# Attention and experts in 32 units: one run of projections and one run of transposes in units 11 to 30

### What does this kernel compute?

```python
xn = _layernorm(x, axis=-1)
# attention
kv = (xn @ w_kv_down) @ w_kv_up
k, v = kv[..., :HD], kv[..., HD:]            # HD = 16 heads x 64
q = xn @ w_q
att = einsum('bqhd,bkhd->bhqk', q, k) * HEAD_SIZE ** -0.5
att = softmax(where(causal, att, -inf))
y = einsum('bhqk,bkhd->bqhd', att, v).reshape(B, T, HD) @ w_out
# experts
top1 = argmax(xn @ Wg.T)
h = gelu((xhat * s_e + b_e) @ w1 + bb1)      # for each expert e
y_ffn += (top1 == e) * (h @ w2 + bb2)
out = x + y + y_ffn
```

### Which lines change?

In steps 11 to 30 (`joined`) TensorE computes queries, values and keys in one run behind the third score set, then transposes all five banks in one run. The values go to `pt1` and the keys to `by`; the transposes go to `pt0`, `bx`, `pt1`, `pt0`, `bx`. VectorE takes the low queries ahead of the minima of set 2 and copies transposed banks 0, 1 and 2; ScalarE copies 3 and 4, and takes the values and high keys ahead of the exponentials of set 2. The number of operations on TensorE is the same.

```diff
+        def joined(u):
+            return LOGITS[-1] < u < UNITS - 1
+
+        def tb_of(u):
+            return (pt[0], bx, pt[1], pt[0], bx) if joined(u) else (pt[0], pt[1], pt[0], pt[1], by)
+
+        def vbank(u):
+            return pt[1] if joined(u) else by
+
+        def bank_of_keys(u):
+            return by if joined(u) else bx
...
 ScalarE, step(u, k):
+                if joined(u):
+                    exps(u, k, 0, 0)
+                    exps(u, k, 0, 1)
+                    exps(u, k, 1, 0)
+                    high_queries_of(u + 1, 1 - k % 2)
+                    exps(u, k, 1, 1)
+                    values(u + 1, (k + 1) % ROUND)
+                    high_keys(u + 1, 1 - k % 2)
+                    exps(u, k, 2, 0)
+                    exps(u, k, 2, 1)
+                    turned(u - 1, kp, 3)
+                    turned(u - 1, kp, 4)
+                    late(u)
+                    return
...
 VectorE, step(u, k, r):
+                if joined(u):
+                    minima(u, k, 0)
+                    minima(u, k, 1)
+                    inverse(u, i, 0)
+                    keep(u - 2, 2 * (r if k >= 2 else r - 1) + ko % 2, ko // 2)
+                    low_queries_of(u + 1, 1 - i)
+                    minima(u, k, 2)
+                    inverse(u, i, 1)
+                    turned(u - 1, kp, 0)
+                    turned(u - 1, kp, 1)
+                    low_keys(u + 1, 1 - i)
+                    turned(u - 1, kp, 2)
+                    inverse(u, i, 2)
+                    aside(u)
+                    return
...
 TensorE, step(u, k, r):
+                if joined(u):
+                    pe.wait_ge(a_k, u + 1)
+                    pe.wait_ge(a_e, 6 * u - 2)
+                    scores_of(u, k, 0)
+                    pe.wait_ge(a_e, 6 * u)
+                    scores_of(u, k, 1)
+                    pe.wait_ge(a_v, u + 1)
+                    pe.wait_ge(a_c, 2 * (u - 1))
+                    pe.wait_ge(v_c, 3 * (u - 1))
+                    pv(ko)
+                    pe.wait_ge(a_e, 6 * u + 2)
+                    scores_of(u, k, 2)
+                    if kn < 2 and rn > 0:
+                        pe.wait_ge(d_wqk[kn], 16 * rn)
+                    project_q(kn)
+                    if kn == 0:
+                        pe.wait_ge(d_wv, 16 * rn)
+                    project_v(kn, pt[1])
+                    pe.wait_ge(v_n, u - 1)
+                    project_k(kn, by)
+                    pe.wait_ge(g_n, 3 * (u - 1) + 1)
+                    turn(u - 1, kp, 0)
+                    pe.wait_ge(v_q, u + 2)
+                    turn(u - 1, kp, 1)
+                    pe.wait_ge(g_n, 3 * (u - 1) + 2)
+                    pe.wait_ge(a_v, u + 2)
+                    turn(u - 1, kp, 2)
+                    pe.wait_ge(v_c, 3 * (u - 1) + 1)
+                    turn(u - 1, kp, 3)
+                    pe.wait_ge(g_n, 3 * (u - 1) + 3)
+                    pe.wait_ge(v_c, 3 * (u - 1) + 2)
+                    turn(u - 1, kp, 4)
+                    return
```

More of the change, by code:

```diff
@@ L189, in attention_and_experts @@
         TURN_SET = (0, 0, 1, 1, 2)
-        tb_of = (pt[0], pt[1], pt[0], pt[1], by)
+        def joined(u):
[6 more added lines that the diff above has]
+            return by if joined(u) else bx
         ROOTS = ((0, slice(0, TT)), (0, slice(TT, NT)), (1, slice(0, NT)))
@@ L423, in high_keys @@
                 act.wait_ge(s_k, u + 1)
-                nc.scalar.activation(KH[i][:], bx[:], ACT.Copy).then_inc(a_k, 1)
+                nc.scalar.activation(KH[i][:], bank_of_keys(u - 1)[:], ACT.Copy).then_inc(a_k, 1)
             def values(n, k):
@@ L429, in values @@
                 j = TT // 2 * (k % 2)
-                nc.scalar.activation(VS[k // 2 % 2][:, j:j + TT // 2, :], by[:].rearrange("p (t c) -> p t c", c=2 * P),
+                nc.scalar.activation(VS[k // 2 % 2][:, j:j + TT // 2, :],
+                                     vbank(n - 1)[:].rearrange("p (t c) -> p t c", c=2 * P),
                                      ACT.Copy).then_inc(a_v, 1)
@@ L445, in turned @@
                 act.wait_ge(s_t, 5 * u + m + 1)
-                src = tb_of[m]
+                src = tb_of(u + 1)[m]
                 for h, j, c0 in TURNS[m]:
@@ L616, in low_keys @@
                 dve.wait_ge(a_k, u + 1)
-                nc.vector.tensor_tensor(KL[i][:], bx[:], KH[i][:].bitcast(F32), ALU.subtract).then_inc(v_k, 1)
+                nc.vector.tensor_tensor(KL[i][:], bank_of_keys(u - 1)[:], KH[i][:].bitcast(F32), ALU.subtract).then_inc(v_k, 1)
             dve.wait_ge(d_x[0], 16)
@@ L647, in choose, with minima @@
                 nc.vector.tensor_tensor(pick[:], pick[:], tops[1], ALU.is_ge).then_inc(v_pick, 1)
-            def minima(u, k, n):
+            def minima(u, k, n, heads=range(2)):
                 i = k % 2
                 dve.wait_ge(s_st, 3 * u + n + 1)
-                for h in range(2):
+                for h in heads:
                     src = sbank[(3 * k + n) % 2][h]
@@ L870, in project_q, with project_k, project_v @@
                 last.then_inc(s_q, 1)
-            def project_k(k):
+            def project_k(k, dst):
                 c = slice(k // 2 * T, (k // 2 + 1) * T)
                 for n, (w, xx) in enumerate(((2, xh), (3, xh), (2, xl))):
-                    last = mm(bx[:], w_qk[:, k % 2, w, :], xx[:, c], start=n == 0, stop=n == 2)
+                    last = mm(dst[:], w_qk[:, k % 2, w, :], xx[:, c], start=n == 0, stop=n == 2)
                 last.then_inc(s_k, 1)
-            def project_v(k):
+            def project_v(k, dst):
                 for t in range(TT // 2):
@@ L883, in project_v @@
                     for n, (xx, w) in enumerate(((xh, 0), (xh, 1), (xl, 0))):
-                        last = mm(by[:, 2 * P * t:2 * P * (t + 1)].rearrange("p (q c) -> p q c", q=2), xx[:, c],
+                        last = mm(dst[:, 2 * P * t:2 * P * (t + 1)].rearrange("p (q c) -> p q c", q=2), xx[:, c],
                                   w_v[:, :, w, :], start=n == 0, stop=n == 2)
@@ L902, in turn @@
             def turn(u, k, m):
-                i, dst = k % 2, tb_of[m]
+                i, dst = k % 2, tb_of(u + 1)[m]
                 for h, j, c0 in TURNS[m]:
@@ L959, in step @@
                         pe.wait_ge(v_xl, 3)
-                    project_v(kn)
+                    project_v(kn, by)
                     pe.wait_ge(v_q, u + 2)
-                    project_k(kn)
+                    project_k(kn, bx)
                 if turns:
@@ L1008, in _ @@
             pe.wait_ge(v_fold, 2)
-            project_v(0)
+            project_v(0, by)
             pe.wait_ge(v_q, 1)
-            project_k(0)
+            project_k(0, bx)
             columns()
```

### What did one profiled run look like?

The page is one execution under the profiler, slowest core; times in us unless marked ns, Lnnn a source line. Parts: engine busy times, 40 slices in busy tenths (PEclk is TensorE's granted clock), DMA queues, the critical chain, the costliest instruction groups (busy, mean ns, idle before and its releaser), DMA issues.

```text
span 371.3 us, 7561 instructions
## 1 busy us (share of the span) xinstructions
PE 359.3 (97%) x2561; PEld 267.8 (72%) x2561; DVE 310.2 (84%) x1038; ACT 266.4 (72%) x790; POOL 300.8 (81%) x299
## 2 busy tenths in 40 slices
PE   7779999999999999999999999999999999999996
PEld 6447777777778777777777777777777777756774
DVE  4847898888888788999999999999999888839994
ACT  3267777777666677777777777777777888787781
POOL 2199999888889879989999999999999999922541
PEclk9957999999999999999999999999999999999999
DMA  5500000001001000030000000174000000400001
GB/s 164 157 2 1 1 2 3 0 31 56 2 3 14 2 0 3 8 101 2 1 3 1 2 3 28 58 173 84 1 2 2 0 4 0 137 6 2 28 29 56
DMA packets 15177, 10.85 MB, mean 29 GB/s; under 512 B 4194, under 2 KB 12940, under 8 KB 15116
## 3 DMA queue, kind: packets, MB, share of 16 engines
q1 hardware_dynamic: 12980, 9.14, 9.1%
q10 hardware_dynamic: 2160, 1.25, 1.1%
HBM read 6.84 MB, written 1.18 MB: 22 GB/s over the span
## 4 chain that ended last, share of the span: by engine, by line
PE 87%; DVE 7%; ACT 2%; DMA 1%; POOL 1%; issue 1%; DVEq 0%; POOLq 0%
PE by L915 19%; PE s L898 19%; PE pt L906 15%; PE bx L869 7%; PE bx L875 7%; PE by L884 6%; PE by L906 4%; PE pt L1062 2%; PE pt L1068 2%; PE pt L1063 2%; DVE w_later L782 1%; PE s L1025 1%; DMA yT<-in_L_attn_x_dram 1%; PE bx L818 1%; PE bx L837 1%; DVE s L657 1%
## 5 line engine op out<-in xcount | busy, mean ns | idle before, releaser
L345 POOL TENSOR_SCALAR PR<-PR,rden 128x512 f32<-128x512 f32 (+3 forms) x256 | 273.8, 1090 | 24.2 <-DVE rden L669 24.1
L439 ACT ACTIVATE PR<-s,mn 128x512 f32<-128x512 f32 (+3 forms) x256 | 131.9, 527 | 57.2 <-DVE mn L657 57.2
L657 DVE CUSTOM_DVE_ANT_0 s<-s,pos_qk 128x512 f32<-128x512 f32 (+3 forms) x256 | 117.3, 518 | 1.0 <-PE s L898 0.9
L915 PE MATMUL by<-PT,VS 128*64 128x256 f32 (+3 forms) x512 | 76.0, 439 | 0.3 <-issue 0.3
L906 PE MATMUL pt<-ident,PR 128*128 128x128 f32 x512 | 66.7, 273 | 0.4 <-DVE PT L675 0.3
L906 PEld LDWEIGHTS pt<-ident,PR 128*128 128x128 f32 x512 | 59.4, 140 | 10.2 <-issue 1.7
L915 PEld LDWEIGHTS by<-PT,VS 128*64 128x64 f32 x512 | 34.3, 136 | 39.4 <-issue 32.9
L439 ACT ACTIVATION_READ_ACCUMULATOR PR<-s,mn 128x1 f32 x256 | 52.3, 204 | 0.0
L898 PE MATMUL s<-KH,QH 64*128 64x512 f32 (+3 forms) x256 | 47.1, 365 | 0.7 <-ACT KH L424 0.7
L448 ACT ACTIVATE PT<-pt 128x512 f32<-128x512 f32 (+2 forms) x96 | 40.6, 458 | 9.7 <-PE pt L906 9.7
L675 DVE COPY PT<-pt 128x512 f32<-128x512 f32 (+2 forms) x96 | 45.5, 502 | 1.2 <-PE pt L906 1.2
(11 more groups left out here) (178 smaller groups left out, 540.4 us busy)
## 6 DMA issues: line engine op xcount, KB each, us to landing
w_later<-picks_dram SPq DMA_DIRECT2D x32, 64.0 KB, 2.3
w_qk<-w_later SPq DMA_DIRECT2D x6, 256.0 KB, 2.4
PR<-in_L_attn_x_dram SPq DMA_DIRECT2D x4, 256.0 KB, 4.1
yT<-in_L_attn_x_dram ACTq DMA_DIRECT2D x3, 256.0 KB, 4.7
yT<-in_L_attn_w_kv_up_dram SPq DMA_DIRECT2D x2, 384.0 KB, 4.1
w_v<-w_later SPq DMA_DIRECT2D x3, 256.0 KB, 2.5
out_dram<-VS SPq DMA_DIRECT2D x3, 256.0 KB, 2.3
w_later<-in_L_attn_w_out_dram SPq DMA_DIRECT2D x1, 512.0 KB
```

Source lines behind the costliest of these rows:

```text
L345: last = nc.gpsimd.tensor_scalar(rows, rows, rden[i][:, col:col + 1], None, ALU.mult)
L439: last = nc.scalar.activation(PR[i][h][:, ROWS[j]:ROWS[j] + w], src[:, c0:c0 + w], ACT.Exp, scale=-1.0, bias=mn[i][:, col:col + 1], accum_ ...
L657: last = nc.vector.tensor_tensor_reduce(out=src[:, c0:c0 + w], in0=src[:, c0:c0 + w], in1=pos_qk[:, 512 - w:512], scale=1.0, scalar=3.0e38 ...
L915: last = mm(by[h * DH:(h + 1) * DH, j * P:T], VS[s][:, j, i * P + h * DH:i * P + (h + 1) * DH], PT[h][:, j, j * P:T], start=j == 0, stop=j ...
```

### How long did it take before?

| | before |
|---|---|
| median of 3 | 373.05 us (371.91 to 373.05) |
| profiled execution | 373.05 us, span 371.3 us |
| TensorE matmul (PE) busy | 359.3 us, 97% |
| VectorE (DVE) busy | 310.2 us, 84% |
| GpSimd (POOL) busy | 300.8 us, 81% |
| ScalarE (ACT) busy | 266.4 us, 72% |
| mean granted TensorE clock | 0.981 of full speed |

### What happened to the run time?

The edit cost 2.3% of the run time.

| | before | after |
|---|---|---|
| median | 372.48 us (371.46 to 373.05, 4 runs) | 380.59 us (380.12 to 381.63, 4 runs) |
| ratio | | 1.023, 95% interval 1.0208 to 1.0251 |
| span of the profiled execution | 371.3 us | 378.8 us |
| PE busy | 359.3 us, 97% | 365.3 us, 96% |
| DVE busy | 310.2 us | 307.7 us |

A forecast was written before the change was run, and what follows sets the result against it. TensorE, busy 97%, was taken to set the pace, with the fourth and fifth banks waiting for VectorE's copies. Units of 9.42 us gave 20 x 0.28 = 5.6 us slower, 378.7 us; predicted 379.0 us, range 374.5 to 382.5.

The forecast's parts named there:

- The path, as predicted: VectorE per unit: low queries start at 6.12 us, minima end 7.45, reciprocal 7.55, two copies end near 8.85.
- from the second copy to the next unit: Unit's end: second copy ends near 8.85, fifth bank starts near 8.95, takes 0.44, unit ends near 9.42 us.
- the way back: Semaphore's way from VectorE's second copy to TensorE's fifth bank, estimated at 0.1 us.
- the saved turn from transposes to projections: TensorE, each unit: one turn fewer from transposes back to projections wins about 0.08 us.
- perhaps: TensorE, each unit: win perhaps 0.15 us with the keys' wait gone from that spot; 1.6 to 3 us in 20 units.
- slack on ScalarE: ScalarE and GpSimd keep some slack under the change; no size given.
- the other side: Copies come 0.5 us earlier, both banks free in time, only saved switches left: near 370.5 us; faster 0.14.

### Why was the prediction right in direction and range, and where its steps missed?

**The cause.** The change made the kernel slower (372.5 to 380.6 us) because TensorE waits in every one of the 20 units for VectorE to empty the first two banks of transposes. There are three banks for five blocks of transposes, and the fourth and fifth reuse the first and second. When those two copies on VectorE were cut to a quarter (the rest of the probabilities is then not copied), with all orders and waits left alone, the kernel took 371.5 us and a unit 9.13 instead of 9.57 us, against 9.15 in the kernel before. The cut also takes other work off VectorE, about 0.7 us in a unit; that less work is not needed is seen from the two edits of order below, which take away none and together bring back 0.32 of the 0.42 us.

**The path, as predicted.** The prediction followed queries, high part, low part, minima of set 2, reciprocal and two copies. Counted as it did, from the start of score set 0 in the chain (184.56 in the unit read), it had the low queries start at 6.12 us, the first copy at 7.55 and the second copy end at 8.85; the trace has 190.70 - 184.56 = 6.14, 192.12 - 184.56 = 7.56 and 193.38 - 184.56 = 8.82. It is a loop through three engines, although VectorE is busy for only 81% of the span and idle for 1.38 us in the same unit. The Trainium skill, Perfetto Trace Analysis, section Optimization Strategy, says that a gap which repeats on the engine that should be saturated can mean that there are too few buffers in PSUM or SBUF for the next tile; the trace agrees, with 20 waits of up to 0.2 us on the copy and 20 more of that size ahead of the fifth bank. No run gave the transposes a fourth bank.

**What makes the copies late.** Two things together. With the minima of set 2 put ahead of the low queries alone, the kernel took 378.5 us (9.41 us a unit): the copy then waited for the first bank, which stands behind the keys. With the first bank put ahead of the keys alone, it took 380.3 us (9.58 us): the bank was ready 0.93 us before VectorE came to it. With both it took 375.0 us (9.25 us). The order in the kernel before has both properties, and copies only one of the first two banks on VectorE and the other on ScalarE, here in the kernel before:

```profile
189.89 0.61 ACT L448 ACTIVATE PT<-pt 128x512 f32<-128x512 f32 x1
```

**The term that was too small: from the second copy to the next unit.** The forecast was 9.42 us for a unit, 0.28 us lost in each and 5.6 us in all, on 373.05 us for the kernel before; the traces have 0.42 to 0.45 lost. Its terms, 8.85 for the end of the second copy, 0.10 for the way back to TensorE and 0.44 for the fifth bank, add up to 9.39 and not 9.42. The unit read took 9.59, between first matmuls at 184.49 and 194.08. Between these the copy ended at 193.38 - 184.49 = 8.89, the first matmul of the fifth bank came 0.15 behind it (193.53), and the next unit's first matmul 0.55 behind that. So of the 0.20 us from 9.39 to 9.59, 0.11 lie in the fifth bank, 0.05 in the way back and 0.04 in the copies. The last 0.04 is the choice of the starting point: from the chain's start the copies ended 0.03 us ahead of the forecast, as said above, and the chain puts a unit's start 0.07 us behind its first matmul. The 0.44 was the length of a piece in the chain, counted between modelled ends; the distance between starts was the one to take, and it was 0.53 in the kernel before too:

```profile
182.41 0.60 PE L906 MATMUL by<-ident,PR 128*128 128x128 f32 x4
182.94 0.50 PE L898 MATMUL s<-KH,QH 64*128 64x512 f32 x2
```

So the fifth bank itself is only 0.02 us longer after the wait (0.55 against 0.53).

**The step that failed: the saved turn from transposes to projections.** One turn fewer was put at 0.08 us a unit because the values took 0.72 us where their columns need 0.64. Behind the queries they take 0.71. With the first bank ahead of the keys, the sequence bank, keys, bank took 1.58 us, and 1.57 in one run. The turn has no price here that can be seen. What did shrink are the keys, from 0.79 to 0.69 us, the part that the prediction had as "perhaps": in the kernel before their weight load started at 189.87, right behind the low queries, which ended at 189.82 and freed the bank.

```profile
189.87 0.30 PEld L875 LDWEIGHTS bx<-xh,w_qk 128*128 128x128 f32 x2
```

```profile
190.05 0.79 PE bx L875 x3
```

The runs do not test this wait alone.

**The step that half failed: slack on ScalarE.** ScalarE was to keep slack, and for the 8 us it did: with its exponentials of set 1 put back ahead of the high queries the kernel took 382.2 us, no gain. But behind the main wait there was a second. With short copies the third bank still came about 0.08 us late, since ScalarE copied the values out of its bank only at 198.47, and the load came at 198.59. With short copies and ScalarE's order put back, the kernel took 370.2 us, a ratio of 0.9954 (0.994 to 0.9968), 9.06 us a unit. So the idea was worth 0.09 us a unit, or 1.7 us, with free banks and less copying on VectorE. That this is near the 370.5 us that the prediction named for the other side is in part luck: it came there by the saved turn, which gave nothing, and the keys' shorter wait stands in its place. As built the change gave 0.10 on the keys and lost over 0.5 on the banks.

### What carries over to other kernels?

When an engine with no idle time gets a longer run of one kind of work, count the banks against the time to empty one. Each tile past the number of banks starts no earlier than the end of the copy that frees its bank, plus the way back (here 0.15 us to the first matmul), and that copy starts at the later of two times: the end of the tile in the bank, and the moment when the copying engine has done what stands before it. Here the first tile was done at 191.88 and its copy began at 192.12. When work is moved on the busy engine, look at the producer's place and the copier's order together: here one edit alone gave 0.16 us in a unit, the other nothing, and both together 0.32. A sum of this kind is best made from distances between starts, not from the lengths of pieces.

### What did the runs show that I had not expected?

- TensorE passes from 128 x 128 transposes to projections and back at no visible cost: 1.58 against 1.57 us for the same work (two banks and the keys), broken and in one run.
- From the end of VectorE's copy to TensorE's first matmul into the freed bank it is 0.15 us for the fifth bank in each of four kernels (193.38 to 193.53, 249.95 to 250.10, 248.26 to 248.41, 243.03 to 243.18), and to its weight load 0.12 us (193.38 to 193.50). The fourth bank's weight load starts 0.06 us behind the first copy (192.78 to 192.84). The fifth bank's matmuls have two waits ahead of them, on GpSimd and on VectorE, and the fourth's have one; that this makes the difference was not tried. The Trainium skill, Perfetto Trace Analysis, section Identifying Dependency Chains, says that an instruction that waits on several engines may have separate semaphore instructions with the further waits put ahead of it. It fits that the profile put this gap down to "issue" and not to VectorE.
